# Bias folds inside the second attention's loop, six-chunk rings and a moved cast in the expert tiles

## The chip, the cores and the metric
One core of one Trainium2 chip runs the whole model. The metric is the device time of that core in microseconds, the median of several executions. The kernel before took 2056.74 us (median of 3 runs, 2052.93 to 2056.87).

## The reference, cut to what matters
64 sequences of 128 tokens, width 192. An embedding is followed by a 12-head attention, then by a block that has an attention of its own and a mixture of 8 experts, of which each token uses 2:

```python
def _moe_mlp(xn, gate_w, w1, b1, w2, b2):
    logits = xn @ gate_w                                  # [8192, 8]
    top_logits, top_idx = jax.lax.top_k(logits, 2)
    top_gates = jax.nn.softmax(top_logits, axis=-1)
    gates = jnp.zeros((T, 8)).at[jnp.arange(T)[:, None], top_idx].set(top_gates)
    h = gelu(jnp.einsum('td,edh->teh', xn, w1) + b1)      # w1 [8, 192, 768]
    y = jnp.einsum('teh,ehd->ted', h, w2) + b2            # w2 [8, 768, 192]
    return jnp.einsum('ted,te->td', y, gates)
# the block: x = x + attention(layer_norm(x, g1, b1)); return x + moe(layer_norm(x, g2, b2))
```

## The kernel before
There are three stages, each a block in which every engine runs its own software pipeline: a turn holds steps of several sequences or tiles, and semaphores join the engines. The first two stages take one sequence a turn and end with the second attention, which also writes each token's normalised row into two of eight expert queues in memory. The third takes 71 tiles of 256 rows, each of one expert. In it each tile's 768 hidden values are six chunks (`HC`) of 128: the up projection is five f16 matmuls of 256 columns a chunk, ScalarE's GELU writes `hf` in f32, VectorE splits it into `h_hi` (a cast) and `h_lo` (the rest), and the down projection is six f16 matmuls of 192 columns a chunk. `hf`, `h_hi` and `h_lo` have three buffers each (`DEPTH`). The "fold" adds the second norm's bias, multiplied by an expert's first weight, to that expert's bias `b1`: twelve f32 matmuls of one column for each expert, three experts at the end of the second attention's block and five in the first turns of the experts' block. Raw weights go through five staging buffers (`STAGES`), so experts 5, 6 and 7 reuse those of 0, 1 and 2.

Of the kernel before, what the change touches and what calls it, by code (L numbers as in the profile page):

```python
# [132 lines left out]
def phases(nc, A, out, h_all, ident, ident16, ones_rows, neg_low, half_pow, pairs, sb, sem, n_seq):  # L133
    psum = [pairs[i // 2][:, i % 2, :] for i in range(8)]
    with ExitStack() as later:
        def kept(n, s, d):
            return sb(n, s, d, later)

        route = Route(nc, kept, n_seq)
        given = SecondWeights(kept, sem, n_seq)  # L140
        with ExitStack() as ctx, phase_semaphores(nc) as own:
            first_attention(nc, A, h_all, ident, ident16, ones_rows, neg_low, half_pow, pairs, given, route,
                            lambda n, s, d: sb(n, s, d, ctx), own, n_seq)
        mix = Mixture(h_all, kept, sem)
        table = TileTable(route.tiles, kept, sem)
        with ExitStack() as ctx, phase_semaphores(nc) as own:
            second_attention(nc, A, h_all, ident, ident16, ones_rows, half_pow, pairs, given, route, mix, table,
                             lambda n, s, d: sb(n, s, d, ctx), own, n_seq)
        with ExitStack() as ctx:
            experts(nc, A, ident, ident16, half_pow, given.norm2, psum, route, mix, table, out, lambda n, s, d: sb(n, s, d, ctx), sem)  # L150
# [636 lines left out]
def second_attention(nc, A, h_all, ident, ident16, ones_rows, half_pow, pairs, given, route, mix, table, sb, sem, n_seq):  # L787
# [160 lines left out]
    AHEAD = 3  # L948

# [8 lines left out]
    with block:  # L958
        @block.sync
        def _(sp):  # L960
            mix.load_consts(nc, sp, A, route.tiles)
            for e in range(mix.STAGES):
                mix.load(sp, A, e)
            sp.wait_ge(tokens_ready, 2)
            for a in range(TILE // P):
                sp.dma_start(route.total[route.tokens + a * P:route.tokens + (a + 1) * P, :], mix.padding[:, a, 0:D]).then_inc(mix.total_set, 16)
            with sp.Fori(0, n_seq) as t:
                sp.wait_ge(h_ready, t + 1)
                sp.dma_start(route.total[bass.ds(P * t, P), :], h_all[:, seq(t)]).then_inc(mix.total_set, 16)
            table.pad_queues(sp, route, mix)  # L970
            for e in range(mix.EARLY):
                sp.wait_ge(mix.lo_ready, 3 * e + 3)
                sp.wait_ge(mix.folded, e + 1)
                mix.load(sp, A, mix.STAGES + e)
# [201 lines left out]
        def _(dve):  # L1176
# [197 lines left out]
            dve.wait_ge(running_ready, n_seq)  # L1374
            table.make(nc, dve, route, mix, bank_st[0][:, 0, :], prob[0][:, 0, 0:2, :])
# [4 lines left out]
        def _(pe):  # L1380
# [101 lines left out]

            def transpose_o(t, u):
                pe.wait_ge(o_ready, t + 1)
                wait(pe, x1_ready, t)
                transpose_x(bank_e, o_norm).then_inc(ot_filled, 1)
# [33 lines left out]
            def turn(run):  # L1520
                run(project_v, 1)
                run(scores_all, 1)
                run(transpose_z2, 4)
                run(transpose_z, 0)
                run(project_out, 3)
                run(gate_logits, 4)
                run(project, 0, 0)
                run(weigh_values, 2, 1)
                run(weigh_values, 2, 0)
                run(transpose_prob, 1, 0, 1)  # L1530
                run(count, 5)
                run(transpose_prob, 1, 1, 1)
                run(transpose_prob, 1, 1, 0)
                run(transpose_prob, 1, 0, 0)
                run(transpose_o, 2)
                run(project, 0, 1)

            pipeline(pe, n_seq, turn, AHEAD + 2, 4)
            pe.wait_ge(x1_ready, n_seq)
            table.spread(nc, pe, bank_st[0][:, 0, :], prob[0][:, 0, 0:2, :], ident)  # L1540
            for e in range(mix.FOLDED):
                mix.fold(nc, pe, bank_e, given.norm2, e)
# [17 lines left out]
class Mixture:  # L1560
# [5 lines left out]
    FOLDED = 3  # L1566
# [24 lines left out]

    def load(self, eng, A, e):
        u = e % self.STAGES
        load_split(eng, self.raw_loaded[u], self.raw1[u], A["L0_ffn_w1"][e], HID)
        eng.dma_start(self.raw2[u][:], A["L0_ffn_w2"][e].rearrange("(c p) d -> p c d", p=P)).then_inc(self.raw_loaded[u], 16)

# [12 lines left out]
    def split_high(self, nc, act, e):  # L1609

        act.wait_ge(self.raw_loaded[e % self.STAGES], 64 * (e // self.STAGES) + 64)
# [16 lines left out]
    def fold(self, nc, pe, bank, norm2, e):  # L1628

        u = e % self.STAGES  # L1630
        pe.wait_ge(self.raw_loaded[u], 64 * (e // self.STAGES) + 64)
# [102 lines left out]
def experts(nc, A, ident, ident16, half_pow, norm2, psum, route, mix, table, out, sb, sem):  # L1734
# [19 lines left out]
    hf = ring("hf", [P, TILE], F32, DEPTH)  # L1754
    h_hi = ring("h_hi", [P, TILE], F16, DEPTH)
    h_lo = ring("h_lo", [P, TILE], F16, DEPTH)
    y_sum = sb("y_sum", [P, A2, D], F32)
    y_out = ring("y_out", [P, A2, D], F32)
    bank_x, bank_h, bank_y, bank_t = psum[0:2], psum[2:2 + DEPTH], psum[5:7], psum[7]

    b1_ready = sem("c_b1_ready")
# [36 lines left out]
    with block:  # L1798
        @block.sync
        def _(sp):  # L1800
# [12 lines left out]
            def load_expert(e, u):  # L1813

                if isinstance(e, int) and mix.STAGES + mix.EARLY <= e < N_EXP:
                    sp.wait_ge(mix.lo_ready, 3 * (e - mix.STAGES) + 3)
                    sp.wait_ge(mix.folded, e - mix.STAGES + 1)
                    mix.load(sp, A, e)
# [35 lines left out]
        def _(act):  # L1854
# [12 lines left out]

            def gelu(j, u, c):
                k = j * HC + c
                act.wait_ge(h_filled, k + 1)  # L1870
                wait(act, h_lo_ready, k - DEPTH + 1)
                if isinstance(j, int) and j < N_EXP and c == 0:
                    act.wait_ge(b1_ready, j + 1)
                nc.scalar.activation(hf[c % DEPTH][:], bank_h[c % DEPTH][:, 0:TILE], ACT.Gelu,  # L1874
                                     bias=mix.b1[:, bass.ds(expert[u] * HC + c, 1)], scale=1.0 / W_SCALE).then_inc(gelu_ready, 1)

            def turn(run):
# [3 lines left out]
                run(gelu, 2, 3)  # L1881
                run(gelu, 2, 4)
                run(take_x, 0)
                run(gelu, 2, 5)
                run(gelu, 1, 0)
                run(gelu, 1, 1)
                run(gelu, 1, 2)

# [7 lines left out]
        def _(dve):  # L1896
# [7 lines left out]
            def take_fold(first, last):  # L1904
                dve.wait_ge(mix.folded, last)
                c = slice(HC * first, HC * last)
                nc.vector.tensor_tensor(mix.b1[:, c], bank_t[:, 2 * P + HC * first:2 * P + HC * last], mix.b1_raw[:, c], ALU.add
                                        ).then_inc(b1_ready, last - first)

            def add_bias(e, u):  # L1910
                if isinstance(e, int) and mix.FOLDED <= e < N_EXP:
                    take_fold(e, e + 1)

            take_fold(0, mix.FOLDED)

            def h_high(j, u, c):
                k = j * HC + c
                dve.wait_ge(gelu_ready, k + 1)
                wait(dve, chunk_used, k - DEPTH + 1)
                nc.vector.tensor_copy(h_hi[c % DEPTH][:], hf[c % DEPTH][:]).then_inc(h_hi_ready, 1)  # L1920

            def h_low(j, u, c):
                dve.wait_ge(h_hi_ready, j * HC + c + 1)
                nc.vector.tensor_tensor(h_lo[c % DEPTH][:], hf[c % DEPTH][:], h_hi[c % DEPTH][:], ALU.subtract).then_inc(h_lo_ready, 1)  # L1924
# [27 lines left out]
            def turn(run):  # L1952
                run(split_low, -2)
                run(add_bias, -4)
                run(load_expert, 1)
                run(gates_of, 0)
                run(h_high, 1, 3)
                run(h_low, 1, 3)
                run(h_high, 1, 4)
                run(h_low, 1, 4)  # L1960
                run(h_high, 1, 5)
                run(h_low, 1, 5)
                run(h_high, 0, 0)
                run(h_low, 0, 0)
                run(h_high, 0, 1)
                run(h_low, 0, 1)
                run(add_b2, 1)
                run(gate_y, 1)
                run(h_high, 0, 2)
                run(h_low, 0, 2)  # L1970
# [4 lines left out]
        def _(pe):  # L1975
# [5 lines left out]

            def fold(e, u):
                if isinstance(e, int) and mix.FOLDED <= e < N_EXP:
                    pe.wait_ge(b1_ready, e)
                    mix.fold(nc, pe, bank_t, norm2, e)
# [25 lines left out]
            def down(j, u, c):  # L2011
# [7 lines left out]
                for a in range(A2):  # L2019
                    dst = bank_y[u % 2][:, a * D:(a + 1) * D]  # L2020
                    tok = slice(a * P, (a + 1) * P)
                    mm(dst, h_hi[c % DEPTH][:, tok], wh, c == 0 and a == 0, False, skip_group_check=True)
                    mm(dst, h_hi[c % DEPTH][:, tok], wl, False, False, skip_group_check=True)
                    last = mm(dst, h_lo[c % DEPTH][:, tok], wh, False, c == HC - 1, skip_group_check=True)
                last.then_inc(chunk_used, 1)

            def turn(run):
                run(fold, -3)
                run(recall_expert, 3)
                run(recall_expert, 2)  # L2030
                run(load_expert, 1)
                run(up, 2, 2)
                run(down, 3, 5)
                run(up, 2, 3)
                run(up, 2, 4)
                run(down, 2, 0)
                run(down, 2, 1)
                run(up, 2, 5)
                run(transpose_x, 0)
                run(down, 2, 2)  # L2040
                run(down, 2, 3)
                run(up, 1, 0)
                run(up, 1, 1)
                run(down, 2, 4)

# [39 lines left out]
```

## Time and profile before
| what | value |
|---|---|
| median time of 3 runs | 2056.74 us |
| the profiled execution's own time | 2054.2 us |
| its span | 2052.4 us |
| TensorE matmul (PE) busy | 1808.2 us, 88% |
| VectorE (DVE) busy | 1587.9 us, 77% |
| ScalarE (ACT) busy | 1315.5 us, 64% |
| GpSimd (POOL) busy | 1040.1 us, 51% |
| mean granted TensorE clock | 0.962 of full speed |

The span is what the profiler recorded of one execution; the busy times are shares of it, taken over three stages with different limits. On the timeline the first attention runs to about 760 us, the second from about 800 to 1397 us, and the expert tiles from about 1417 us to the end. PE's records overlap, since matmuls are pipelined: a record's mean length is not its cost, the group's busy time is.

### The profile page before, as it was taken

What the parts mean: (1) busy time and instruction counts of PE and PEld (TensorE: products, weight loads), DVE (VectorE), ACT (ScalarE), POOL (GpSimd) and SP (SyncE); (2) the same over time, 40 slices, a digit from 0 to 9 for tenths busy, and PEclk for the clock granted to TensorE, in tenths of its full rate; (3) what the DMA queues carried; (4) which work ended last, traced back from release to release, by engine and by line L of the source; (5) the groups of instructions that cost most, each with busy time, mean ns of one, the idle gap of its engine ahead of it and who ended that gap; (6) DMA issues with size and microseconds to landing.
All of it is one profiled execution on the core that took longest, in us unless ns stands there. A gap on an engine that the chain in (4) does not pass through costs nothing. (4 is left out here: it accounts for less than half of the span.)

```text
span 2052.4 us, 75575 instructions
## 1 busy us (share of the span) xinstructions
PE 1808.2 (88%) x24428; PEld 1577.9 (77%) x24429; DVE 1587.9 (77%) x4570; ACT 1315.5 (64%) x3610; POOL 1040.1 (51%) x2080
## 2 busy tenths in 40 slices
PE   2999999999999995988888888867888888888894
PEld 2899999999999993777777777757777777777773
DVE  5788888888888875899999999973677777777773
ACT  2777777777777773888888888863444444444441
POOL 4444444445444421478777777871244434434442
PEclk8999999999999998999999999985799999999997
DMA  4101111110101006011110001114233333333335
GB/s 112 31 23 27 25 26 26 25 27 24 28 23 29 23 12 155 14 38 35 35 35 33 33 33 35 35 40 130 37 49 48 53 47 47 53 47 46 54 48 146
DMA packets 88862, 91.71 MB, mean 45 GB/s; under 512 B 20989, under 2 KB 80619, under 8 KB 88687
## 3 DMA queue, kind: packets, MB, share of 16 engines
q0 software_dynamic: 35808, 45.71, 12.4%
q1 hardware_dynamic: 52911, 41.85, 7.3%
q10 hardware_dynamic: 64, 3.15, 0.4%
q8 instruction: 43, 0.70, 0.1%
q14 instruction: 36, 0.29, 0.0%
HBM read 55.75 MB, written 41.20 MB: 47 GB/s over the span
## 5 line engine op out<-in xcount | busy, mean ns | idle before, releaser
L1841 POOL DMA_INDIRECT total<-y_out,dest x142 | 226.2, 1593 | 353.8 <-DVE y_out L1949 309.9
L1874 ACT ACTIVATE hf<-banks,b 128x256 f32<-128x256 f32 x426 | 201.7, 474 | 239.1 <-PE banks L1977 202.0
L1977 PE MATMUL banks<-c_xt,h_all 128*128 128x256 f16 x2130 | 286.0, 277 | 15.3 <-ACT hf L1874 12.1
L1977 PE MATMUL banks<-w_hi,h_hi 128*128 x852 | 212.3, 249 | 48.2 <-DVE h_lo L1924 48.2
L1977 PEld LDWEIGHTS banks<-c_xt,h_all 128*128 x2130 | 197.7, 99 | 60.1 <-issue 29.8
L404 ACT ACTIVATE prob<-banks,low 128x128 f32<-128x128 f32 x768 | 220.3, 382 | 36.0 <-DVE low L539 36.0
L1977 PE MATMUL banks<-w_hi,h_lo 128*128 x852 | 210.6, 247 | 0.0
L1977 PE MATMUL banks<-w_lo,h_hi 128*128 x852 | 210.4, 247 | 0.0
L1120 ACT ACTIVATE u_prob<-banks,u_low 128x128 f32<-128x128 f32 x768 | 205.7, 414 | 0.3 <-DVE u_low L1265 0.3
L1924 DVE TENSOR_TENSOR h_lo<-hf,h_hi 128x256 f16<-128x256 f32 x426 | 183.0, 429 | 14.7
L1920 DVE CAST h_hi<-hf 128x256 f16<-128x256 f32 x426 | 137.2, 322 | 63.9 <-ACT hf L1874 62.9
L625 PE MATMUL banks<-xt_hi,w_qk_a_hi 128*128 128x128 f16 x768 | 169.3, 220 | 4.1 <-DVE xt_c L527 4.1
L1041 POOL DMA_INDIRECT x_queue<-u_rows,u_slot_now x128 | 133.3, 1042 | 71.9 <-POOL u_slot_now L1037 40.4
L625 PE MATMUL banks<-xt_alo,w_qk_a_hi 128*128 128x128 f16 x768 | 169.1, 220 | 0.0
L625 PE MATMUL banks<-xt_hi,w_qk_a_lo 128*128 128x128 f16 x768 | 169.1, 220 | 0.0
L625 PE MATMUL banks<-xt_b,w_qk_b_hi 128*128 128x128 f16 x768 | 169.1, 220 | 0.0
L625 PE MATMUL banks<-xt_c,w_qk_b_lo 128*128 128x128 f16 x768 | 169.1, 220 | 0.0
L344 POOL TENSOR_SCALAR var_eps<-moments 128x1 f32<-128x1 f32 x64 | 14.7, 230 | 268.1 <-issue 268.0
L1977 PEld LDWEIGHTS banks<-w_hi,h_hi 128*128 128x128 f16 x852 | 83.1, 98 | 85.7 <-issue 67.0
L1265 DVE TENSOR_REDUCE u_low<-banks 128x6 f32<-128x768 f32 x128 | 120.2, 941 | 23.6 <-PE banks L1382 23.6
L1866 ACT COPY c_xt<-banks 128x768 f16<-128x768 f16 x71 | 56.7, 798 | 104.2 <-PE banks L1993 104.2
L539 DVE TENSOR_REDUCE low<-banks 128x6 f32<-128x768 f32 x128 | 120.7, 943 | 1.5 <-PE banks L625 1.5
(327 smaller groups left out, 6796.9 us busy)
## 6 DMA issues: line engine op xcount, KB each, us to landing
x_rows<-x_queue SPq DMA_DIRECT2D x71, 196.0 KB, 2.6
total<-h_all SPq DMA_DIRECT2D x64, 96.0 KB, 1.6
raw_w<-in_L_ffn_w SPq DMA_DIRECT2D x8, 576.0 KB, 10.1
raw_w<-in_L_ffn_w SPq DMA_DIRECT2D x8, 384.0 KB, 9.5
raw_w<-in_L_ffn_w SPq DMA_DIRECT2D x16, 192.0 KB, 9.0
total<-y_out,dest POOLq DMA_INDIRECT x142, 3.6
x_queue<-u_rows,u_slot_now POOLq DMA_INDIRECT x128, 2.5
x_queue<-padding SPq DMA_DIRECT2D x8, 196.0 KB, 2.4
```

Source lines behind the costliest of these rows:

```text
L404: last = nc.scalar.activation(prob[j][:, x, c, :], bank_st[j][:, x, c * P:(c + 1) * P], ACT.Exp, bias=low[j][:, x, c:c + 1], scale=-1.0)
L539: nc.vector.tensor_reduce(low[j][:], bank_st[j][:, :, 0:HALF].rearrange("p x (c k) -> p x c k", k=P), AX, ALU.min).then_inc(low_ready[j], 1)
L625: return nc.tensor.matmul(dst, lhsT, rhs, start=start, stop=stop)
L1041: nc.gpsimd.indirect_dma_start(out=route.x_queue, out_offset=bass.IndirectOffsetOnAxis(ap=slot_now[w][:, i:i + 1].bitcast(U32), axis=0), i ...
L1120: last = nc.scalar.activation(prob[j][:, x, c, :], bank_st[j][:, x, c * P:(c + 1) * P], ACT.Exp, bias=low[j][:, x, c:c + 1], scale=-1.0)
L1265: nc.vector.tensor_reduce(low[j][:], bank_st[j][:, :, 0:HALF].rearrange("p x (c k) -> p x c k", k=P), AX, ALU.min).then_inc(low_ready[j], 1)
L1841: nc.gpsimd.indirect_dma_start(out=route.total, out_offset=bass.IndirectOffsetOnAxis(ap=dest[u][:, a:a + 1].bitcast(U32), axis=0), in_=y_o ...
L1866: nc.scalar.copy(xt[u % 2][:].rearrange("p k t -> p (k t)"), bank_x[u % 2].bitcast(F16)[:, 0:3 * TILE]).then_inc(x_ready, 1)
L1874: nc.scalar.activation(hf[c % DEPTH][:], bank_h[c % DEPTH][:, 0:TILE], ACT.Gelu, bias=mix.b1[:, bass.ds(expert[u] * HC + c, 1)], scale=1.0 ...
L1920: nc.vector.tensor_copy(h_hi[c % DEPTH][:], hf[c % DEPTH][:]).then_inc(h_hi_ready, 1)
L1924: nc.vector.tensor_tensor(h_lo[c % DEPTH][:], hf[c % DEPTH][:], h_hi[c % DEPTH][:], ALU.subtract).then_inc(h_lo_ready, 1)
L1977: return nc.tensor.matmul(dst, lhsT, rhs, start=start, stop=stop, **k)
```

## The change
All eight folds move into the second attention's TensorE pipeline, one in each of eight successive early turns, so the loads of raw weights get a new order (first weights of experts 5, 6 and 7, then experts 3 and 4, then 0, 1 and 2 once the folds have read the buffers). One VectorE operation adds all of `b1` at that block's end. In the experts' block the rings of `hf`, `h_hi` and `h_lo` have six buffers, one for each chunk; the cast to `h_hi` goes from VectorE to ScalarE; and the order of steps in a turn is new on TensorE, VectorE and ScalarE, with the down projection of a tile about one tile behind its up projection. `bank_h`, the up projection's PSUM banks, stays at three.

```diff
@@ -946,6 +946,7 @@
...
+    FOLD_AT = 3
@@ -959,8 +960,7 @@
...
         def _(sp):
...
-            for e in range(mix.STAGES):
-                mix.load(sp, A, e)
+            mix.load_all(sp, A)
@@ -970,7 +970,7 @@
...
-                sp.wait_ge(mix.folded, e + 1)
+                sp.wait_ge(mix.folded, N_EXP)
@@ -1372,6 +1372,8 @@
...
+            dve.wait_ge(mix.folded, N_EXP)
+            nc.vector.tensor_tensor(mix.b1[:], bank_e[:, 2 * P:2 * P + N_EXP * HC], mix.b1_raw[:], ALU.add)
@@ -1480,6 +1482,12 @@
...
+            def fold(t, u):
+                if isinstance(t, int) and FOLD_AT <= t < FOLD_AT + N_EXP:
+                    wait(pe, x1_ready, t)
+                    mix.fold(nc, pe, bank_e, given.norm2, t - FOLD_AT)
@@ -1532,14 +1540,13 @@
...
+                run(fold, 2)
...
-            pipeline(pe, n_seq, turn, AHEAD + 2, 4)
+            pipeline(pe, n_seq, turn, AHEAD + 6, 4)
...
-            for e in range(mix.FOLDED):
-                mix.fold(nc, pe, bank_e, given.norm2, e)
@@ -1563,7 +1570,8 @@
...
-    FOLDED = 3
+    AHEAD = N_EXP - STAGES
+    FOLDS = tuple(range(STAGES, N_EXP)) + tuple(range(AHEAD, STAGES)) + tuple(range(AHEAD))
@@ -1589,10 +1597,29 @@
...
+    def loads(self, e):
+        u = e % self.STAGES
+        return 48 * (u < self.AHEAD) + 64 * (e // self.STAGES + 1)
+    def load_first(self, eng, A, e):
+        u = e % self.STAGES
+        load_split(eng, self.raw_loaded[u], self.raw1[u], A["L0_ffn_w1"][e], HID)
     def load(self, eng, A, e):
...
-        load_split(eng, self.raw_loaded[u], self.raw1[u], A["L0_ffn_w1"][e], HID)
+        self.load_first(eng, A, e)
...
+    def load_all(self, eng, A):
+        for e in range(self.STAGES, N_EXP):
+            self.load_first(eng, A, e)
+        for e in range(self.AHEAD, self.STAGES):
+            self.load(eng, A, e)
+        for e in range(self.AHEAD):
+            eng.wait_ge(self.folded, e + 1)
+            self.load(eng, A, e)
@@ -1608,7 +1635,7 @@
     def split_high(self, nc, act, e):
-        act.wait_ge(self.raw_loaded[e % self.STAGES], 64 * (e // self.STAGES) + 64)
+        act.wait_ge(self.raw_loaded[e % self.STAGES], self.loads(e))
@@ -1625,10 +1652,11 @@
...
-    def fold(self, nc, pe, bank, norm2, e):
+    def fold(self, nc, pe, bank, norm2, n):
+        e = self.FOLDS[n]
...
-        pe.wait_ge(self.raw_loaded[u], 64 * (e // self.STAGES) + 64)
+        pe.wait_ge(self.raw_loaded[u], 48 if e >= self.STAGES else self.loads(e))
@@ -1731,7 +1759,7 @@
...
-def experts(nc, A, ident, ident16, half_pow, norm2, psum, route, mix, table, out, sb, sem):
+def experts(nc, A, ident, ident16, half_pow, psum, route, mix, table, out, sb, sem):
@@ -1751,14 +1779,13 @@
...
-    hf = ring("hf", [P, TILE], F32, DEPTH)
-    h_hi = ring("h_hi", [P, TILE], F16, DEPTH)
-    h_lo = ring("h_lo", [P, TILE], F16, DEPTH)
+    hf = ring("hf", [P, TILE], F32, HC)
+    h_hi = ring("h_hi", [P, TILE], F16, HC)
+    h_lo = ring("h_lo", [P, TILE], F16, HC)
...
-    bank_x, bank_h, bank_y, bank_t = psum[0:2], psum[2:2 + DEPTH], psum[5:7], psum[7]
-    b1_ready = sem("c_b1_ready")
+    bank_x, bank_h, bank_y = psum[0:2], psum[2:2 + DEPTH], psum[5:7]
@@ -1814,7 +1841,6 @@
...
-                    sp.wait_ge(mix.folded, e - mix.STAGES + 1)
@@ -1865,26 +1891,36 @@
...
+            def h_high(j, u, c):
+                k = j * HC + c
+                act.wait_ge(gelu_ready, k + 1)
+                wait(act, chunk_used, k - HC + 1)
+                nc.scalar.copy(h_hi[c][:], hf[c][:]).then_inc(h_hi_ready, 1)
             def gelu(j, u, c):
...
-                wait(act, h_lo_ready, k - DEPTH + 1)
-                if isinstance(j, int) and j < N_EXP and c == 0:
-                    act.wait_ge(b1_ready, j + 1)
-                nc.scalar.activation(hf[c % DEPTH][:], bank_h[c % DEPTH][:, 0:TILE], ACT.Gelu,
+                wait(act, h_lo_ready, k - HC + 1)
+                nc.scalar.activation(hf[c][:], bank_h[c % DEPTH][:, 0:TILE], ACT.Gelu,
...
             def turn(run):
                 run(split_high, -3)
                 run(recall_expert, 2)
                 run(load_expert, 1)
-                run(gelu, 2, 3)
+                run(h_high, 3, 5)
                 run(gelu, 2, 4)
-                run(take_x, 0)
+                run(h_high, 2, 0)
                 run(gelu, 2, 5)
                 run(gelu, 1, 0)
+                run(h_high, 2, 1)
+                run(h_high, 2, 2)
                 run(gelu, 1, 1)
+                run(h_high, 2, 3)
                 run(gelu, 1, 2)
+                run(take_x, 0)
+                run(gelu, 1, 3)
+                run(h_high, 2, 4)
@@ -1901,27 +1937,9 @@
...
-            def take_fold(first, last):
-                dve.wait_ge(mix.folded, last)
-                c = slice(HC * first, HC * last)
-                nc.vector.tensor_tensor(mix.b1[:, c], bank_t[:, 2 * P + HC * first:2 * P + HC * last], mix.b1_raw[:, c], ALU.add
-                                        ).then_inc(b1_ready, last - first)
-            def add_bias(e, u):
-                if isinstance(e, int) and mix.FOLDED <= e < N_EXP:
-                    take_fold(e, e + 1)
-            take_fold(0, mix.FOLDED)
-            def h_high(j, u, c):
-                k = j * HC + c
-                dve.wait_ge(gelu_ready, k + 1)
-                wait(dve, chunk_used, k - DEPTH + 1)
-                nc.vector.tensor_copy(h_hi[c % DEPTH][:], hf[c % DEPTH][:]).then_inc(h_hi_ready, 1)
             def h_low(j, u, c):
...
-                nc.vector.tensor_tensor(h_lo[c % DEPTH][:], hf[c % DEPTH][:], h_hi[c % DEPTH][:], ALU.subtract).then_inc(h_lo_ready, 1)
+                nc.vector.tensor_tensor(h_lo[c][:], hf[c][:], h_hi[c][:], ALU.subtract).then_inc(h_lo_ready, 1)
@@ -1951,23 +1969,16 @@
             def turn(run):
                 run(split_low, -2)
-                run(add_bias, -4)
-                run(load_expert, 1)
+                run(load_expert, 3)
+                run(gate_y, 4)
+                run(h_low, 3, 4)
                 run(gates_of, 0)
-                run(h_high, 1, 3)
-                run(h_low, 1, 3)
-                run(h_high, 1, 4)
-                run(h_low, 1, 4)
-                run(h_high, 1, 5)
-                run(h_low, 1, 5)
-                run(h_high, 0, 0)
-                run(h_low, 0, 0)
-                run(h_high, 0, 1)
-                run(h_low, 0, 1)
-                run(add_b2, 1)
-                run(gate_y, 1)
-                run(h_high, 0, 2)
-                run(h_low, 0, 2)
+                run(h_low, 3, 5)
+                run(h_low, 2, 0)
+                run(h_low, 2, 1)
+                run(h_low, 2, 2)
+                run(add_b2, 3)
+                run(h_low, 2, 3)
@@ -1978,11 +1989,6 @@
...
-            def fold(e, u):
-                if isinstance(e, int) and mix.FOLDED <= e < N_EXP:
-                    pe.wait_ge(b1_ready, e)
-                    mix.fold(nc, pe, bank_t, norm2, e)
@@ -2019,29 +2025,28 @@
...
-                    mm(dst, h_hi[c % DEPTH][:, tok], wh, c == 0 and a == 0, False, skip_group_check=True)
-                    mm(dst, h_hi[c % DEPTH][:, tok], wl, False, False, skip_group_check=True)
-                    last = mm(dst, h_lo[c % DEPTH][:, tok], wh, False, c == HC - 1, skip_group_check=True)
+                    mm(dst, h_hi[c][:, tok], wh, c == 0 and a == 0, False, skip_group_check=True)
+                    mm(dst, h_hi[c][:, tok], wl, False, False, skip_group_check=True)
+                    last = mm(dst, h_lo[c][:, tok], wh, False, c == HC - 1, skip_group_check=True)
...
             def turn(run):
-                run(fold, -3)
-                run(recall_expert, 3)
                 run(recall_expert, 2)
-                run(load_expert, 1)
-                run(up, 2, 2)
-                run(down, 3, 5)
-                run(up, 2, 3)
-                run(up, 2, 4)
+                run(recall_expert, 1)
+                run(load_expert, 0)
+                run(up, 1, 2)
+                run(transpose_x, 0)
+                run(up, 1, 3)
                 run(down, 2, 0)
                 run(down, 2, 1)
-                run(up, 2, 5)
-                run(transpose_x, 0)
+                run(up, 1, 4)
                 run(down, 2, 2)
+                run(up, 1, 5)
+                run(up, 0, 0)
                 run(down, 2, 3)
-                run(up, 1, 0)
-                run(up, 1, 1)
                 run(down, 2, 4)
+                run(up, 0, 1)
+                run(down, 2, 5)
```

## Rows read from the trace of the kernel before
**Rows 1.** Windows: second attention's loop, then the experts' steady tiles.
```profile
1000.00:1300.00 300.00, 260.17 (x4435) 224.78 (x4432) 273.75 (x990) 259.19 (x856) 238.62 (x685) 1.00 0.10 34
...
1560.00:2000.00 440.00, 391.61 (x3942) 323.72 (x3940) 317.56 (x933) 193.39 (x383) 181.52 (x163) 1.00 0.32 49
```
The columns are the window and its length in us, busy us (and instructions) of PE, PE's weight loads, DVE, ACT and POOL, the granted TensorE clock, the share of DMA time and GB/s.

**Rows 2.** Groups by line: tiles, 1600 to 1900 us; last row, 1395 to 1450 us.
```profile
L1977 PE MATMUL banks<-c_xt,h_all 128*128 128x256 f16 x1114 | 146.3, 273 | 9.7 <-ACT hf L1874 7.7
...
L1977 PE MATMUL banks<-w_hi,h_hi 128*128 x445 | 110.1, 247 | 24.7 <-DVE h_lo L1924 24.7
...
L1874 ACT ACTIVATE hf<-banks,b 128x256 f32<-128x256 f32 x223 | 105.8, 474 | 119.7 <-PE banks L1977 98.5 <-DVE h_lo L1924 16.3
...
L1907 DVE TENSOR_TENSOR b<-banks,b_raw 128x6 f32<-128x6 f32 (+1 forms) x4 | 0.7, 165 | 22.6 <-PEq L130 12.8 <-PE banks L1635 9.8
```
A row holds line, engine, operation, output and inputs with their shapes and the number of instructions, then busy us and mean ns of one, then idle us before the group and what ended it.

**Rows 3.** Chain of waits, 1385 to 1500 us: start, length, what (folds).
```profile
1437.11 0.51 PE banks L1635 x2
...
1448.12 0.31 PE banks L1635 x2
```

More of the change, by code:

```diff
@@ L149, in phases @@
         with ExitStack() as ctx:
-            experts(nc, A, ident, ident16, half_pow, given.norm2, psum, route, mix, table, out, lambda n, s, d: sb(n, s, d, ctx), sem)
+            experts(nc, A, ident, ident16, half_pow, psum, route, mix, table, out, lambda n, s, d: sb(n, s, d, ctx), sem)
 def first_attention(nc, A, h_all, ident, ident16, ones_rows, neg_low, half_pow, pairs, given, route, sb, sem, n_seq):
```

## Prediction
> In the experts' steady tiles TensorE is the limit: busy 391.6 of 440 us at full clock, VectorE 317.6, ScalarE 193.4 [rows 1]. A tile is 30 up matmuls, so 1114 of them in 300 us are 37 tiles of 8.1 us. TensorE's idle time there is 9.7 us before up matmuls and 24.7 us for h_lo, together 0.93 us a tile [rows 2]. Six-chunk rings and a down projection one tile later take away most of that wait. ScalarE, busy 3.6 us a tile [rows 1], gains six casts; with a GELU of the same shape at 474 ns as the bound of a cast [rows 2] it comes to under 3.6 + 6 x 0.47 = 6.4 us, below the 7.2 us of TensorE's own work but close, and the PSUM banks stay three, so I count 0.65 of the 0.93 us. Some 66 tiles lie past the start: 43 us less.
>
> At the seam, VectorE sits 12.8 us at the barrier, which TensorE reaches only after three folds [rows 2]; I count 11 us. The other five folds run in the first tiles, a pair of passes taking 0.51 us at half clock and 0.31 us later [rows 3]; twelve pairs make 6.1 or 3.7 us a fold, about 27 us in all, of which splitting the weights on VectorE keeps some 7: 20 us less.
>
> Against that, eight folds of 3.7 us enter the attention's turns, where TensorE is busy 260.2 and VectorE 273.8 of 300 us [rows 1]. A turn of about 9.2 us has 1.2 us of slack on TensorE, so each costs 2.5 to 3.7 us: 25 us more.
>
> Sum: 2057 - 43 - 11 - 20 + 25 = 2008 us.
>
> The strongest way to a slower kernel is ScalarE: in its fixed order casts, GELUs and the copy of x wait for each other, and TensorE, with still three PSUM banks, waits for GELUs; at 8.6 us a tile the tiles would cost 33 us more than now instead of 43 less, and the kernel would take 2084 us.
>
> I predict 2008 us, with a range of 1978 to 2036 us; the chance of faster by over 0.2% is 0.92, within 0.2% 0.02, slower 0.06.

## The result and the profile after
The changed kernel takes 1979.99 us (median of 4 runs, 1976.59 to 1982.06) against 2056.26 us for the kernel before (4 runs): ratio 0.9631, 95% interval 0.9613 to 0.9648. That is 76 us less where 49 were forecast.

The page's first lines after:

```profile
span 1978.4 us, 75771 instructions
...
PE 1777.4 (90%) x24428; PEld 1595.5 (81%) x24429; DVE 1450.7 (73%) x4139; ACT 1425.4 (72%) x4036; POOL 1047.1 (53%) x2080
```

Windows after, columns as in [rows 1]; the first two lie among the folds, the last is the steady tiles:

```profile
860.00:900.00 40.00, 40.00 (x468) 36.31 (x466) 24.31 (x90) 23.80 (x78) 20.89 (x60) 0.79 0.48 125
900.00:950.00 50.00, 49.91 (x591) 45.31 (x583) 32.36 (x115) 30.13 (x95) 25.86 (x76) 0.79 0.07 22
...
1000.00:1300.00 300.00, 261.07 (x4445) 225.72 (x4446) 274.09 (x991) 259.72 (x857) 238.90 (x683) 1.00 0.10 34
...
1550.00:1900.00 350.00, 346.80 (x3758) 322.94 (x3757) 199.87 (x573) 262.57 (x678) 179.88 (x157) 1.00 0.40 60
```

Groups by line after, 1550 to 1900 us, the answer to [rows 2]:

```profile
L1988 PE MATMUL banks<-c_xt,h_all 128*128 128x256 f16 x1568 | 213.9, 273 | 1.2 <-ACT hf L1904 0.6 <-issue 0.4
...
L1988 PE MATMUL banks<-w_hi,h_hi 128*128 x626 | 154.1, 246 | 2.0 <-DVE h_lo L1942 2.0
...
L1904 ACT ACTIVATE hf<-banks,b 128x256 f32<-128x256 f32 x313 | 143.7, 476 | 87.2 <-DVE h_lo L1942 81.7 <-PE banks L1988 5.3
...
L1898 ACT CAST h_hi<-hf 128x256 f16<-128x256 f32 x313 | 116.6, 407 | 0.2
```

TensorE's idle time fell from 34.4 us in 300 to about 3.2 in 350. 1568 up matmuls are 52.3 tiles, so a tile takes 6.70 us instead of 8.1. TensorE's busy time for a tile fell as well, from 265.6 us for 37.1 tiles (7.15 us) to 346.8 us for 52.3 (6.63 us), although its instructions are the same. Outside the folds the attention's loop runs as before: TensorE is busy 261 of the 300 us from 1000 to 1300, and was busy 260.

Where the stages begin and end is read from two tiles, the attention's exponentials and the transposes of x. "first and last start" stand behind the durations. Before:

```profile
L1120 ACT ACTIVATE u_prob<-banks,u_low x768: 358/413/464, 815.4 to 1365.5; 128x128 f32<-128x128 f32 x192
```
```profile
L1993 PE MATMUL banks<-ident,x_rows x426: 219/219/314, 1423.1 to 2006.1; 128*128 128x128 f16 x142
```

After:

```profile
L1120 ACT ACTIVATE u_prob<-banks,u_low x768: 359/412/464, 816.1 to 1406.1; 128x128 f32<-128x128 f32 x192
```
```profile
L1999 PE MATMUL banks<-ident,x_rows x426: 216/219/314, 1455.4 to 1930.3; 128*128 128x128 f16 x142
```

| stretch | before | after | difference |
|---|---|---|---|
| up to the first exponential | 815.4 | 816.1 | +0.7 |
| second attention's loop | 550.1 | 590.0 | +39.9 |
| from there to the first tile's transposes | 57.6 | 49.3 | -8.3 |
| first to last tile's transposes | 583.0 | 474.9 | -108.1 |
| from there to the end of the span | 46.3 | 48.1 | +1.8 |

These add up to the spans' difference of 74.0 us. Two large terms stand against each other, and both came out larger than forecast: the tiles and the attention's loop.

### The profile page after: what moved, and what is told of

The parts are those of the page before. It is cut to its first block and busy times, and to the rows that moved or that the text cites. A ratio compares the mean times of both kernels' runs of the same rounds, so it can differ in the third digit from the quotient of the medians.

```text
span 1978.4 us, 75771 instructions
## 1 busy us (share of the span) xinstructions
PE 1777.4 (90%) x24428; PEld 1595.5 (81%) x24429; DVE 1450.7 (73%) x4139; ACT 1425.4 (72%) x4036; POOL 1047.1 (53%) x2080
## 5 line engine op out<-in xcount | busy, mean ns | idle before, releaser
L1988 PE MATMUL banks<-c_xt,h_all 128*128 128x256 f16 x2130 | 292.2, 274 | 6.5 <-ACT hf L1904 3.9
L1904 ACT ACTIVATE hf<-banks,b 128x256 f32<-128x256 f32 x426 | 196.4, 476 | 119.1 <-DVE h_lo L1942 103.9
L1942 DVE TENSOR_TENSOR h_lo<-hf,h_hi 128x256 f16<-128x256 f32 x426 | 169.3, 424 | 116.4 <-ACT h_hi L1898 109.1
L1898 ACT CAST h_hi<-hf 128x256 f16<-128x256 f32 x426 | 158.3, 407 | 0.2
L1270 DVE TENSOR_TENSOR u_pt_lo<-banks,u_pt_hi 128x768 f16<-128x768 f32 x128 | 116.1, 947 | 7.6 <-ACT u_pt_hi L1128 7.5
L544 DVE TENSOR_TENSOR pt_lo<-banks,pt_hi 128x768 f16<-128x768 f32 x128 | 116.2, 948 | 4.0 <-ACT pt_hi L412 3.9
```

The costliest lines, as they stand in the source:

```text
L544: nc.vector.tensor_tensor(pt_lo[j][:], bank_st[j][:, :, 0:HALF], pt_hi[j][:], ALU.subtract).then_inc(pt_lo_ready[j], 1)
L1898: nc.scalar.copy(h_hi[c][:], hf[c][:]).then_inc(h_hi_ready, 1)
L1904: nc.scalar.activation(hf[c][:], bank_h[c % DEPTH][:, 0:TILE], ACT.Gelu, bias=mix.b1[:, bass.ds(expert[u] * HC + c, 1)], scale=1.0 / W_SCA ...
L1942: nc.vector.tensor_tensor(h_lo[c][:], hf[c][:], h_hi[c][:], ALU.subtract).then_inc(h_lo_ready, 1)
L1988: return nc.tensor.matmul(dst, lhsT, rhs, start=start, stop=stop, **k)
```

## What held the tiles before
This is VectorE's timeline before, for one tile: start, length, what, and in brackets the idle time ahead and its releaser.

```profile
1699.95 0.56 DVE L1941 SCALAR_TENSOR_TENSOR y_sum<-banks,b 128x384 f32<-128x384 f32 x1 [0.54 <-PE banks L1977]
1700.63 0.56 DVE L1949 TENSOR_TENSOR y_out<-y_sum,gate 128x384 f32<-128x384 f32 x1
1701.11 0.28 DVE L1920 CAST h_hi<-hf 128x256 f16<-128x256 f32 x1
1701.43 0.43 DVE L1924 TENSOR_TENSOR h_lo<-hf,h_hi 128x256 f16<-128x256 f32 x1
1702.10 0.16 DVE L1930 TENSOR_TENSOR is_first<-x_rows,t_e 128x2 f32<-128x2 f32 x1 [0.25 <-issue]
...
1702.49 0.16 DVE L1935 TENSOR_TENSOR gate<-x_rows,more 128x2 f32<-128x2 f32 x1
1702.66 0.53 DVE L1920 CAST h_hi<-hf 128x256 f16<-128x256 f32 x1
1703.23 0.42 DVE L1924 TENSOR_TENSOR h_lo<-hf,h_hi 128x256 f16<-128x256 f32 x1
...
1707.86 0.56 DVE L1941 SCALAR_TENSOR_TENSOR y_sum<-banks,b 128x384 f32<-128x384 f32 x1 [0.58 <-PE banks L1977]
```

`y_sum` adds the second bias to a tile's down projection, so it waits for the tile's last down matmul. VectorE then does y_out (the gated row), cast and h_lo of chunk 2, the expert's number and the gates, cast and h_lo of chunk 3. Only then, at 1703.8 us, does TensorE go on. Its timeline before, and a line of the chain of waits two microseconds later:

```profile
1703.01 0.25 PE L1977 MATMUL banks<-w_hi,h_lo 128*128 x1
1703.81 0.25 PE L1977 MATMUL banks<-w_hi,h_hi 128*128 x1 [0.56 <-DVE h_lo L1924]
```
```profile
1705.82 0.48 ACT hf L1874
```

TensorE works 1.8 us, waits for one GELU of ScalarE, works 1.4 us more and has then done the tile's last down matmul: the next y_sum starts 4.1 us after TensorE went on. It is a ring of 7.9 us a turn, 3.7 of which are VectorE's, 3.2 TensorE's and 0.5 the GELU's; the rest are hand-overs. No engine of it is full: VectorE works 215 of 300 us. The chain of waits after has nothing of it:

```profile
1699.93 1.59 PE banks L1988 x16
1701.52 0.33 PE banks L1999 x6
1701.86 6.25 PE banks L1988 x66
```

A tile's 66 matmuls take 6.25 us in one piece and its six transposes 0.33 us: 6.6 us, and a tile takes 6.7.

The change touches that ring of waits in three ways: the cast leaves VectorE, the rings of buffers are deeper, and the order of the steps is new. The kernel before took 2055.23 us (13 runs) beside four of the experiments and 2056.63 us (7 runs) beside the two others, the moved steps and the turned folds.

## Experiments

### Casts back on VectorE, new order and six buffers kept
Each of the six casts runs on VectorE just ahead of its `h_low`; ScalarE has none.

```diff
-                nc.scalar.copy(h_hi[c][:], hf[c][:]).then_inc(h_hi_ready, 1)
...
+                dve.wait_ge(gelu_ready, k + 1)
+                wait(dve, chunk_used, k - HC + 1)
+                nc.vector.tensor_copy(h_hi[c][:], hf[c][:]).then_inc(h_hi_ready, 1)
...
+                run(h_high, 3, 4)
                 run(h_low, 3, 4)
...
```


> The changed kernel with the six casts of a tile back on VectorE, each ahead of its h_lo; rings of six and the new order stay. Theory A, the order broke the ring TensorE to y_sum to cast and h_lo to TensorE, and VectorE has room: a tile takes 6.8 to 7.1 us instead of 6.73 and the kernel 1985 to 2005 us. Rival B, VectorE's share of the cast is what held the tiles: a tile is back at 7.8 us or more, the kernel at 2055 us or more.

Measured: 1995.19 us, ratio 0.9719 (0.9685 to 0.9753). In 250 us there are 1084 up matmuls, 36.1 tiles of 6.92 us, and TensorE has no wait for h_lo. The new order with its deeper buffers breaks the ring of waits without the moved cast, as theory A says. Which of the reordered steps does it, TensorE's or VectorE's, this kernel does not tell.

### Six buffers and nothing else
```diff
-    hf = ring("hf", [P, TILE], F32, DEPTH)
-    h_hi = ring("h_hi", [P, TILE], F16, DEPTH)
-    h_lo = ring("h_lo", [P, TILE], F16, DEPTH)
+    hf = ring("hf", [P, TILE], F32, HC)
+    h_hi = ring("h_hi", [P, TILE], F16, HC)
+    h_lo = ring("h_lo", [P, TILE], F16, HC)
...
-                wait(act, h_lo_ready, k - DEPTH + 1)
+                wait(act, h_lo_ready, k - HC + 1)
...
-                wait(dve, chunk_used, k - DEPTH + 1)
+                wait(dve, chunk_used, k - HC + 1)
...
```


> The kernel before with rings of six for hf, h_hi and h_lo and nothing else. Theory A (the order matters): VectorE still does y_sum and y_out ahead of the next cast and h_lo, so TensorE still waits for h_lo once a tile; 7.9 to 8.1 us a tile, the kernel at 2040 to 2057 us. Rival C (the three buffers were the limit): 6.8 to 7.2 us a tile, the kernel at 1970 to 1990 us.

Measured: 2054.4 us, ratio 0.9988 (0.9971 to 1.0005), 8.06 us a tile. From its waits, 1600 to 1850 us (who waited for whom: us in total, times, longest):

```profile
DVE y_sum L1941 <- PE banks L1977: 20.9, 31, 1.1
PE banks L1977 <- DVE h_lo L1924: 19.6, 31, 0.9
```

Both waits are there once in each of 31 tiles, as before. Deeper rings of these three tiles alone do nothing; the PSUM banks were left at three in this kernel as in all the others. The Trainium skill, "Perfetto Trace Analysis", section "Optimization Strategy", says that a gap repeating at regular intervals on the engine that should be full can mean too little room for the next tile. Here twice the buffers left the gap in place, and moving two of VectorE's steps took it away (below).

### The cast alone on ScalarE
The kernel before, with each of the six casts behind its GELU on ScalarE and three buffers.

```diff
-                nc.vector.tensor_copy(h_hi[c % DEPTH][:], hf[c % DEPTH][:]).then_inc(h_hi_ready, 1)
+                nc.scalar.copy(h_hi[c % DEPTH][:], hf[c % DEPTH][:]).then_inc(h_hi_ready, 1)
...
                 run(gelu, 2, 3)
+                run(h_high, 2, 3)
                 run(gelu, 2, 4)
+                run(h_high, 2, 4)
...
```


> The kernel before with the cast on ScalarE, each right behind its GELU, and nothing else: three buffers and the old order stay. Theory A: VectorE's stretch between the last down matmul and the h_lo that TensorE waits for loses two casts, but ScalarE's chain gains them; 7.6 to 8.2 us a tile, the kernel at 2020 to 2060 us. Rival B (the cast on VectorE was the limit): 7.0 us a tile or less, the kernel at 1980 us or less.

Measured: 1980.15 us, ratio 0.9635 (0.9603 to 0.9667), 6.85 us a tile. Theory A was wrong on this: the cast alone, with the old order, three buffers and the folds in their old place, brings the kernel to the same time as the whole change. Its chain of waits, 1700 to 1712 us:

```profile
1700.76 6.25 PE banks L1977 x66
1707.01 0.34 PE banks L1993 x6
1707.35 4.66 PE banks L1977 x48
```

And two groups, 1600 to 1850 us:

```profile
L1977 PE MATMUL banks<-w_hi,h_hi 128*128 x437 | 107.6, 246 | 0.0
...
L1930 DVE TENSOR_TENSOR h_lo<-hf,h_hi 128x256 f16<-128x256 f32 x219 | 92.2, 424 | 90.6 <-ACT h_hi L1872 90.6
```

Taking two casts out of VectorE's part of the ring is enough to open it: TensorE's idle time before the first down matmuls is 0.0, and VectorE now waits for ScalarE without TensorE waiting for it. So either half of the tiles' change does most of the work, and the second half finds little left: of the 8.1 us a tile the cast alone leaves 6.85, the order with its rings 6.92, both together 6.70. Whether it was VectorE's amount of work or its order was still open, since the cast changes both.

### Two steps of VectorE moved, no work taken away
```diff
                 run(split_low, -2)
                 run(add_bias, -4)
-                run(load_expert, 1)
-                run(gates_of, 0)
                 run(h_high, 1, 3)
...
                 run(h_low, 1, 5)
+                run(load_expert, 1)
+                run(gates_of, 0)
```


> The kernel before with two VectorE steps moved by six steps: the load of the expert's number and the three small gate operations come behind h_lo of chunk 5 instead of ahead of the cast of chunk 3. Work, rings and engines stay as before. Theory A (a ring of waits: last down matmul, y_sum, y_out, cast and h_lo of chunk 2, expert's number and gates, cast and h_lo of chunk 3, then TensorE again): some 1.1 us leave the ring, so a tile takes 7.1 to 7.6 us instead of 8.1 and the kernel 1985 to 2025 us. Rival B (the amount of VectorE's work, which stays at 5.8 us a tile, sets the pace): 7.9 to 8.1 us a tile, the kernel at 2040 to 2057 us.

Measured: 1999.19 us, ratio 0.9735 (0.9711 to 0.9758). 1050 up matmuls in 250 us are 35 tiles of 7.14 us. Groups and chain of waits:

```profile
L1977 PE MATMUL banks<-c_xt,h_all 128*128 128x256 f16 x1050 | 137.8, 273 | 5.9 <-ACT hf L1874 5.6
...
L1977 PE MATMUL banks<-w_hi,h_hi 128*128 x420 | 103.6, 247 | 0.0
```
```profile
1700.00 1.45 PE banks L1977 x16
1701.45 0.34 PE banks L1993 x6
1701.78 6.36 PE banks L1977 x66
```

The wait for h_lo is gone with VectorE running the same instructions (195.02 us busy for 35 tiles, 5.6 us each, instead of 5.8). 57 us come from two moved lines, so the ring was the limit and not the amount of VectorE's work. The tile in this chain takes 6.7 us and the mean is 7.14: waits for a GELU are left, 5.6 us in 35 tiles, and short ones that the records count as busy (6.95 us of busy time a tile).

### The folds back where they were
The new tiles with the second attention, loads and folds of the kernel before: three folds after the loop, five in the tiles' first turns on TensorE, each expert's bias added on VectorE two turns later than before the change, as the new order needs.

```diff
-                run(fold, 2)
...
+            for e in range(mix.FOLDED):
+                mix.fold(nc, pe, bank_e, given.norm2, e)
...
+                run(add_bias, -2)
...
+                run(fold, -3)
```


> The new tiles with the folds where they were (three after the attention's loop, five in the first turns of the tiles). Theory A, the folds' move loses time: the attention's loop took 39.9 us more in the changed kernel's trace (last exponential at 1406.1 instead of 1365.5 us, the first at 816.1 instead of 815.4), of which only some 30 come back at the barrier and in the first tiles; the loop is back at 550 us and the kernel takes about 1970 us. Rival B, the move pays by the sum of the prediction, 11 + 20 - 25 = 6 us: the kernel takes about 1986 us.

Measured: 1969.06 us, ratio 0.9579 (0.9550 to 0.9609), 11 us below the changed kernel. From its trace: the attention's loop takes 551.4 us (1369.0 less 817.6) instead of 590.0, the way to the first tile's transposes 57.8 instead of 49.3, the tiles 493.6 instead of 474.9. So the folds' new place costs 38.6 us and gives back 8.5 + 18.7.

### The folds' matmuls turned around
```diff
-            nc.vector.tensor_tensor(mix.b1[:], bank_e[:, 2 * P:2 * P + N_EXP * HC], mix.b1_raw[:], ALU.add)
+            nc.vector.tensor_copy(mix.b1[:], mix.b1_raw[:])
...
-        for c in range(HC):
-            dst, cols = bank[:, 2 * P + HC * e + c:2 * P + HC * e + c + 1], slice(c * P, (c + 1) * P)
-            nc.tensor.matmul(dst, self.raw1[u][:, 0, cols], norm2[:, 1:2], start=True, stop=False)
-            last = nc.tensor.matmul(dst, self.raw1[u][0:DB, 1, cols], norm2[0:DB, 3:4], start=False, stop=True)
+        for c in (0, 1, 2, 0):
+            dst, cols = bank[0:1, 2 * P:4 * P], slice(c * 2 * P, (c + 1) * 2 * P)
+            nc.tensor.matmul(dst, norm2[:, 1:2], self.raw1[u][:, 0, cols], start=True, stop=False)
+            last = nc.tensor.matmul(dst, norm2[0:DB, 3:4], self.raw1[u][0:DB, 1, cols], start=False, stop=True)
```


> The changed kernel with each fold's matmuls turned around: the norm's bias is the one-column weight and the expert's weight streams through, 256 columns in each of eight f32 matmuls a fold, about as long on TensorE as the twelve of one column (3.7 us by the trace). The biases then aren't made: b1 is a copy of its raw values. Theory D (the folds' cost is half clock): the granted clock, which falls to 0.50 behind each fold in the changed kernel (0.79 from 860 to 950 us), stays near 1.0, and the eight folds add some 20 us to the attention's loop instead of 40: the kernel takes about 1960 us. Rival E (the cost is TensorE's time and the order of its steps alone): the loop stays about 40 us longer and the kernel at 1980 us.

Measured: 1968.13 us, ratio 0.9573 (0.9552 to 0.9594). Windows of the changed kernel over one fold (it runs from 879.3 to 882.9 us) and what follows, columns as in [rows 1]:

```profile
880.00:882.00 2.00, 2.00 (x15) 1.90 (x14) 1.75 (x3) 0.96 (x3) 1.20 (x2) 1.00 0.00 0
882.00:884.00 2.00, 2.00 (x20) 1.94 (x20) 0.00 (x0) 0.00 (x0) 1.89 (x4) 0.86 0.37 110
884.00:886.00 2.00, 2.00 (x24) 1.67 (x24) 0.45 (x3) 1.30 (x6) 0.72 (x1) 0.50 0.94 189
886.00:888.00 2.00, 2.00 (x30) 1.41 (x26) 1.12 (x3) 0.66 (x2) 0.00 (x0) 0.50 0.83 216
888.00:890.00 2.00, 2.00 (x16) 1.83 (x15) 1.60 (x5) 1.89 (x8) 0.00 (x0) 0.50 1.04 239
890.00:892.00 2.00, 2.00 (x53) 2.00 (x51) 1.82 (x16) 1.79 (x7) 1.34 (x6) 0.93 1.02 327
```

The same with wide folds (879.2 to 883.3 us):

```profile
880.00:882.00 2.00, 2.00 (x10) 0.33 (x8) 1.66 (x3) 0.73 (x3) 1.12 (x4) 1.00 0.02 4
882.00:884.00 2.00, 2.00 (x15) 0.82 (x14) 0.00 (x0) 0.00 (x0) 1.67 (x3) 1.00 0.14 50
884.00:886.00 2.00, 1.79 (x40) 1.58 (x37) 0.50 (x3) 1.35 (x6) 1.68 (x4) 1.00 0.72 164
886.00:888.00 2.00, 2.00 (x33) 1.59 (x26) 1.95 (x4) 1.56 (x6) 0.00 (x0) 1.00 1.07 290
```

The one-column fold itself runs at full clock; right behind it the granted clock falls to 0.50, which is 1.2 GHz instead of 2.4, and the attention's own matmuls run slowly for some 7 us. By windows of 1 us from 850 to 962 us the same follows each of the eight folds, for some 7 us behind six of them and some 3 us behind two, 48 us in all. With more TensorE time spent on 256 columns at a time (4.2 us a fold instead of 3.6) the clock stays at 1.00. Turning the matmuls changes two things, though: 256 columns stream instead of one, and the weights that are loaded are one column wide instead of 128, so the weight loads are busy 0.33 instead of 1.90 of 2 us. Which of the two keeps the clock up was not tried. The loop takes 578.8 us (1396.9 less 818.1): 11.2 us less than with the narrow folds, 28.7 more than before. The kernel is at 1968, not at the 1960 of theory D. A wide fold takes 0.54 us more of TensorE (4.17 less 3.63), so half clock costs 11 of the 40 us and up to 4 more by estimate (8 x 0.54), and TensorE's time is most of the rest.

## Why the prediction was right in kind and short in size
The main cause of the 76 us is that a ring of waits between TensorE and VectorE was broken in the expert tiles. Before, each tile's last down matmul released VectorE's y_sum (it reads the down projection's sums), behind which stood y_out, a cast and h_lo, the expert's number and gates, and another cast and h_lo. Only then could TensorE go on and, with one GELU of ScalarE between, come to the next tile's last down matmul: about 7.9 us a turn with no engine full. A kernel in which only the expert's number and the gates were moved out of that stretch, with no work taken from any engine, took 1999.19 us instead of 2056.63. The full change brings the steady tile from 8.1 to 6.70 us and the tiles' stage from 583.0 to 474.9 us; against these 108 us stand 40 us that the folds add to the attention's loop.

**That TensorE is the limit of the steady tiles and its waits are what the change removes: right.** Idle time on TensorE fell from 34.4 us in 300 to 3.2 in 350.

**That a tile would keep 7.2 us of TensorE's own work, so that 0.65 of 0.93 us could be won: this step failed.** The floor was read from TensorE's busy share. The same instructions took 7.15 us of busy time a tile before and 6.63 after, so the busy time held 0.5 us of waiting that showed as work; and of the 0.93 us that showed as idle 0.87 went, not 0.65. The tiles gained 1.4 us each. Where the 0.5 us were can be read from the starts of the records before. Down matmuls without a wait start 0.08 us apart, but a record is 0.25 us long. At the wait for h_lo one starts at 1703.01 and the next at 1703.81: TensorE stood for 0.72 us, of which 0.56 show as idle and 0.16 as busy. Up matmuls without a wait start 0.11 us apart and transposes 0.06. Over 1600 to 1900 us the starts lag behind such spacing by 1.5 us a tile, and 0.93 of it shows as idle; over 1550 to 1900 us of the changed kernel they lag by 0.16. The Trainium skill, "Perfetto Trace Analysis", section "Tensor Engine Instruction (MATMUL, LD_WEIGHTS)", says the same of the records: the end of a matmul is an estimate from its size and not observed. The trace agrees: at that wait the idle time it shows is 0.16 us short. So a group's busy time is not its cost either. The better floor is a tile in one piece in the chain of waits of the changed kernel: 6.25 us for its 66 matmuls and 0.33 for its transposes. The same sum comes out of the spacings above: 36 x 0.082 + 30 x 0.109 + 6 x 0.056 = 6.6 us, which could be had before the change.

**That the six-chunk rings and the later down projection take away most of the wait: right as a pair, and only half of the story.** Six buffers alone took 2054.4 us, with a ratio of 0.9988 (0.9971 to 1.0005): no difference. The new order with its six buffers, the folds in the attention's loop and the casts still on VectorE took 1995.19 us with 6.92 us a tile. The new order on three buffers was not tried; by the code it needs more, since the down projection lies a tile behind. And the prediction treated the cast's move to ScalarE as a burden only. Alone, with three buffers and the old order, it took 1980.15 us: it takes two casts out of VectorE's stretch of the ring. The gains do not add: 75 us for the cast alone, and 86 us for all of the tile changes together (1969.06 us with the folds left in their old place).

**That ScalarE could become the limit, at 8.6 us a tile and 2084 us: it did not.** A cast took 407 ns there, under the 474 ns taken as its bound, and ScalarE works 262.57 us for 52.3 tiles, 5.0 us a tile where 6.4 was the bound.

**That the folds' old place cost 11 us at the seam between attention and tiles and 20 us in the first tiles: right within a few us.** With the folds put back and all else as changed, the seam was 8.5 us and the tiles' stage 18.7 us longer.

**That eight folds in the attention's loop cost 25 us: too small.** They cost 38.6 to 39.9 us, 5 us each, and this made the move of the folds a loss: with the folds put back the kernel took 1969.06 us, 11 us less than as changed, where the terms of the prediction made the move a gain of 6. The forecast gave each fold 3.7 us of TensorE less up to 1.2 us of slack in a turn. A turn takes 8.8 us and not the 9.2 it named (34 turns in 300 us), with the same slack. What the sum left out is TensorE's clock. The granted clock was 0.50 behind each of the eight folds of one-column f32 matmuls, for some 7 us behind six of them and some 3 behind two, 48 us in all. A kernel whose folds are turned around, so that 256 columns stream past a weight of one column (it leaves the folded biases out), has more TensorE time in them, 4.2 us a fold instead of 3.6. There the clock stayed at 1.00, the loop was 11.2 us shorter and the kernel took 1968.13 us. So half clock cost 11 of the 40 us, and up to 4 more by estimate (8 x 0.54, what the turned folds take more: 4.17 less 3.63 each); the turned folds' 28.7 us are near the forecast of 25, which counted TensorE's time at full clock alone.

The folds' old place already had it in view. A pair of a fold's passes took 0.51 us at half clock there, which was read as something that the folds met at the seam and not as something that may come with them. In the trace before, this window of almost nothing but folds has TensorE busy for all of its 10 us, at a granted clock of 0.50 (the columns are the window and its length, busy us and instructions of TensorE, its weight loads, VectorE, ScalarE and GpSimd, the granted clock, the share of DMA time and GB/s):

```profile
1420.00:1430.00 10.00, 10.00 (x45) 9.71 (x46) 3.35 (x5) 0.80 (x1) 0.37 (x2) 0.50 0.05 15
```

The Trainium skill, "TensorE: Matmul & The Clock Gate", section "What's actually happening", says that the share of the clock that is granted is set by how busy the engine has been of late. By the records TensorE was busy for all of the stretch in which the clock fell, so the records' busy time did not foretell the fall here. What in the narrow folds brings it about, the one column that streams or the 128 columns of weights that are loaded for it, the runs leave open, since the turned folds change both.

The range held (1979.99 in 1978 to 2036) by luck: 45 us too little gain for the tiles with their first folds (108 measured, 43 + 20 forecast) and 15 us too little cost for the loop are errors of opposite sign. With the loop's cost as forecast the kernel would have been at about 1965 us, outside the range.

## What to carry to other kernels
When the engine that should be full waits once a tile for the same partner, follow the partner's own queue back to what released it: if that is the first engine, it is a ring, and moving the steps in it that nobody waits for may do as much as taking work off (57 us here for two moved lines). Read the floor of a pipelined matmul loop from a piece without waits in the chain, or from the spacing of the records' starts, and not from busy time. When work is moved into a loop, look at the clock behind it too: here a fold of twelve one-column matmuls took 3.6 us of TensorE, and what came after it at half clock cost at least another 1.4 us.

## What the runs showed of the hardware
- One-column f32 matmuls with weights of 128 columns at full clock (twelve in 3.6 us, TensorE busy throughout by the records) were followed by a granted clock of 0.50, eight times of eight. f32 matmuls of 256 columns with one-column weights in their place, 4.2 us of them, were not: 1.00 from 860 to 950 us instead of 0.79.
- TensorE's busy time for one and the same sequence of instructions was 7.15 us with a wait in every tile and 6.63 us without: a stop of 0.72 us showed as 0.56 us of idle time, since a record of 0.25 us covers what a spacing of 0.08 us does not.
- A cast of 128x256 from f32 to f16 took 407 ns on ScalarE and 326 ns on VectorE (mean of 222 before). With the casts on ScalarE TensorE waited 0.6 us for GELUs in 350 us.
